# Pick masks, basis values and message sums of a spline loop in PSUM

### Which function is being tuned?

```python
def _L2_gnn_ref(x, edge_attr, weight, edge_index):
    bu = _tent_basis(edge_attr[:, 0], k1)          # k1 = k2 = 4
    bv = _tent_basis(edge_attr[:, 1], k2)
    basis = (bu[:, :, None] * bv[:, None, :]).reshape(-1, k1 * k2)
    xj = x[edge_index[1]]
    w2 = weight.reshape(k1 * k2, f_in, f_out)      # 32 x 32 each
    msg = basis[:, 0:1] * (xj @ w2[0])
    for k in range(1, k1 * k2):
        msg = msg + basis[:, k:k + 1] * (xj @ w2[k])
    out = jax.ops.segment_sum(msg, edge_index[0], num_segments=n_nodes)
    return out
...
x = _layernorm(x + _L2_gnn_ref(x, edge_attr_2, L2_gnn_weight, edge_index), axis=-1)
```

### What was edited?

Three tensors of the spline loop that stood in SBUF now stand in PSUM: the pick masks of a turn (`pick_bits`, bank 5), the messages of each slot (`messages(c)` in place of `prod`, banks 6 and 7), and the basis values of a turn, which are copied to bank 7 at its head (`turn_basis`, one more VectorE instruction a turn). VectorE and ScalarE read and write them there. Ahead of the loop VectorE waits until ScalarE has copied out what the stage before left in those banks.

```diff
@@ -221,7 +221,6 @@
         cell_i = attr[:, :, :].rearrange("p t d -> p (t d)")[:, 0:T].bitcast(I32)
         src_f = sb("src_f", [NP, T])
         codes = sb("codes", [NP, SLOTS, LS])
-        pick_bits = sb("pick_bits", [NP, SLOTS, LS, PICKS], I32)
         nodes16 = sb("nodes16", [NP, N], F16)
         lot_i = sb("lot_i", [P, LOTS], I32)
         lot_f = sb("lot_f", [NP, LOTS])
@@ -476,6 +475,14 @@
         assert LS * PICKS * 3 * D <= N == LS * LOTS * NP and PICKS * 3 * D <= BANK
         assert 2 * SLOTS * LS * CORNERS * D + LS * NA <= 2 * at and 2 * LS * YROW <= at
 
+        turn_basis = ps[0:NP, 7, 0:CORNERS * L].rearrange("p (t k) -> p t k", k=CORNERS)
+        pick_bits = ps[0:NP, 5, 0:L * PICKS].bitcast(I32).rearrange("p (s t k) -> p s t k", s=SLOTS, k=PICKS)
+
+        def messages(c):
+
+            bank, at = (6, c * LS * D) if c < 3 else (7, CORNERS * L + (c - 3) * LS * D)
+            return ps[0:NP, bank, at:at + LS * D].rearrange("p (t f) -> p t f", f=D)
+
         with nc.Block() as block:
 
 
@@ -1193,7 +1200,7 @@
 
                     for c in range(SLOTS):
                         act.wait_ge(slot_used, slots_n.up())
-                        nc.scalar.activation(parts[:, c, :, 0:D], prod[:, c * LS:(c + 1) * LS, :], ACT.Copy)\
+                        nc.scalar.activation(parts[:, c, :, 0:D], messages(c), ACT.Copy)\
                             .then_inc(high_made, 1)
 
                 high_parts()
@@ -2022,19 +2029,21 @@
 
                     vec.wait_ge(scan_stored[b], len(ORDER[:-1]) * SLOT * ((CH + 1 - b) // 2))
                 slot_n = [Count() for c in range(SLOTS)]
+                vec.wait_ge(group_copied, 6 * len(GROUPS) + len(SPLINE_ORDER))
 
                 def spline_turn(t0, first):
                     if not first:
                         vec.wait_ge(slot_picked, summed.at())
                     vec.tensor_scalar(codes[:, :, :].rearrange("p s t -> p (s t)"), src_f[:, bass.ds(t0, L)], 1.0,
                                       None, ALU.mult)
-                    vec.tensor_scalar(pick_bits[:, :, :, :].rearrange("p s t k -> p (s t) k"),
+                    vec.tensor_scalar(turn_basis, basis[:, bass.ds(t0, L), :], 1.0, None, ALU.mult)
+                    vec.tensor_scalar(pick_bits.rearrange("p s t k -> p (s t) k"),
                                       pick_of[:, :, bass.ds(t0, L)].rearrange("p k t -> p t k"), -1.0, None,
                                       ALU.mult).then_inc(vec_done, 1)
                     settle()
                     for c in range(SLOTS):
                         slot = slots[0:NP, c, :].rearrange("p (t k f) -> p t k f", k=CORNERS, f=D)
-                        msg = prod[:, c * LS:(c + 1) * LS, :]
+                        msg = messages(c)
                         high, mid, low = (parts[:, c, :, i * D:(i + 1) * D] for i in range(3))
 
                         def one_hot(t):
@@ -2043,7 +2052,7 @@
                                               nodes16[:, 0:LOTS * NP], codes[:, c, t:t + 1], None, ALU.is_equal)
 
                         vec.wait_ge(slot_in[c], slot_n[c].up(SLOT * LS))
-                        vec.tensor_tensor(slot, slot, over(basis[:, bass.ds(t0 + c * LS, LS), :], D), ALU.mult)\
+                        vec.tensor_tensor(slot, slot, over(turn_basis[:, c * LS:(c + 1) * LS, :], D), ALU.mult)\
                             .then_inc(vec_done, 1)
                         summed.up()
                         if not first:
```

### What does the profiler show before the change?

How to read it: one execution, slowest core, us unless ns; L and a number is a source line. 1 busy time by engine, 2 the same in 40 slices (tenths; PEclk the granted TensorE clock), 3 DMA queues, 4 the chain that set the end, 5 groups by cost and what they waited for, 6 DMA issues and landing times.

```text
span 2473.3 us, 51102 instructions
## 1 busy us (share of the span) xinstructions
PE 1919.3 (78%) x20474; PEld 1696.9 (69%) x20474; DVE 1784.1 (72%) x4218; ACT 923.5 (37%) x1017; POOL 1706.5 (69%) x1620
## 2 busy tenths in 40 slices
PE   2788886369994899967899945887888876789990
PEld 2788786369993899957889923554555543789990
DVE  7699999365653456535999877877878787588776
ACT  1477877334453255523455541000000000345553
POOL 6777774457775677755677745777777774667774
PEclk7888988589997899968999967999999998899995
DMA  6234432212221222204212232111111111422220
GB/s 225 83 118 135 132 119 94 74 45 76 75 61 46 61 68 68 68 24 173 68 55 67 56 118 100 51 48 47 49 47 49 49 48 29 174 68 61 68 58 21
DMA packets 84657, 189.99 MB, mean 77 GB/s; under 512 B 32016, under 2 KB 50776, under 8 KB 80706
## 3 DMA queue, kind: packets, MB, share of 16 engines
q1 hardware_dynamic: 32802, 134.36, 14.9%
q0 software_dynamic: 51744, 54.17, 10.1%
HBM read 108.02 MB, written 80.41 MB: 76 GB/s over the span
## 4 chain that ended last, share of the span: by engine, by line
PE 33%; POOL 26%; DVE 19%; issue 12%; ACT 6%; DMA 3%; ACTq 0%; POOLq 0%; DVEq 0%; SPq 0%
PE ps L787 32%; POOL edges_d L669 19%; POOL agg L669 4%; POOL rows L669 3%; DVE edges_d L1498 3%; DVE rows L1273 3%; DVE edges_d L1572 2%; DVE bigT L1572 2%; ACT scan L1082 1%; DVE bigT L1643 1%; POOL starts_dram L672 1%; DMA starts_dram<-scan 1%; DVE edges_d L1643 1%; DVE smallT L1246 1%; DVE agg L1246 1%
## 5 line engine op out<-in xcount | busy, mean ns | idle before, releaser
L669 POOL DMA_INDIRECT edges_d<-tab_y_dram,attr x425 | 447.7, 1053 | 155.6 <-issue 129.2
L787 PE MATMUL ps<-nodes,edges_d 125*128 125x160 bf16 x7140 | 498.9, 234 | 60.3 <-DVE nodes L1540 39.0
L787 PEld LDWEIGHTS ps<-nodes,edges_d 125*128 125x128 bf16 x7140 | 498.6, 98 | 60.9 <-DVE nodes L1540 39.4
L669 POOL DMA_INDIRECT rows<-tab_cheb_dram,src_i x374 | 382.3, 1022 | 148.5 <-issue 113.0
L787 PE MATMUL ps<-nodes,aggn 125*128 125x180 bf16 (+2 forms) x3546 | 388.7, 242 | 93.5 <-issue 39.7
L857 PE MATMUL ps<-edges_d,scan 125*125 125x480 bf16 x1700 | 375.9, 380 | 109.2 <-DVE edges_d L2068 109.2
L857 PEld LDWEIGHTS ps<-edges_d,scan 125*125 125x125 bf16 x1700 | 234.5, 141 | 250.6 <-DVE edges_d L2068 113.7
L787 PE MATMUL ps<-nodes,agg 125*128 125x180 bf16 (+2 forms) x3564 | 334.0, 242 | 56.9 <-DVE rows L1273 56.8
L787 PEld LDWEIGHTS ps<-nodes,aggn 125*128 125x128 bf16 x3546 | 287.2, 100 | 98.5 <-issue 59.6
L787 PEld LDWEIGHTS ps<-nodes,agg 125*128 125x128 bf16 x3564 | 281.8, 100 | 61.8 <-DVE rows L1273 49.9
L669 POOL DMA_INDIRECT rows<-tab_dram,src_i x209 | 242.7, 1161 | 69.2 <-issue 62.2
(11 more groups left out here) (382 smaller groups left out, 3107.3 us busy)
## 6 DMA issues: line engine op xcount, KB each, us to landing
src<-srcT_dram SPq DMA_DIRECT2D x70, 437.5 KB
scan_dram<-scan SPq DMA_DIRECT2D x17, 1700.0 KB
scan_dram<-scan SPq DMA_DIRECT2D x34, 425.0 KB
scanD_dram<-scan SPq DMA_DIRECT2D x34, 400.0 KB
tab_y_dram<-edges_d SPq DMA_DIRECT2D x5, 1920.0 KB, 6.0
starts_dram<-scan SPq DMA_DIRECT2D x2, 3400.0 KB, 13.8
edges_d<-tab_y_dram,attr POOLq DMA_INDIRECT x425, 2.5
src<-srcT_dram SPq DMA_DIRECT2D x18, 375.0 KB
```

Source lines behind the costliest of these rows:

```text
L669: pool.indirect_dma_start(o, None, table, bass.IndirectOffsetOnAxis(index, 0)).then_inc(s, SLOT)
L787: ins = pe.matmul(column_ps(name, i), hots_[b][lot][:, i * NP:i * NP + P], parts_[:, part, at:at + PICKS * w], start=(lot == 0 and part == 0),
```

### How fast was the old version?

| what | before |
|---|---|
| median of 3 runs | 2456.57 us (2452.24 to 2459.41) |
| the profiled execution, its own time | 2474.99 us |
| its span in the trace | 2473.3 us |
| TensorE matmul busy over the span | 1919.3 us (78%) |
| VectorE busy | 1784.1 us (72%) |
| GpSimd busy | 1706.5 us (69%) |
| ScalarE busy | 923.5 us (37%) |
| mask step of the spline loop, first and last start | 1510.0 and 2080.7 us |
| GpSimd, VectorE and matmuls busy, 1870 to 2000 us | 100.75, 104.92 and 106.47 of 130 us |

### What happened to the run time?

New time over old: 0.9945, so faster.

The changed kernel takes 2445.36 us (median of 7 runs, 2440.66 to 2447.02) against 2458.22 us (7 runs, 2452.24 to 2463.13): a ratio of 0.9945, 95% interval 0.9933 to 0.9957, or 12.9 us less. The forecast was 2425 us; the time lies 0.6 us inside the upper end of its range, which is owed to the width of the range and not to the gain that was forecast.

The account below looks back on a forecast made before the run. GpSimd's 425 gathers of 1.36 us were taken to bound the spline loop, 577 us. Of 46 us of lengthening 37 would go, lowered to 32 us for additions catching gathers, giving 2425 us, range 2407 to 2446.

Parts of the forecast that it names:

- gathers set the pace of the spline loop: Spline loop: 425 GpSimd gathers at 1.36 us each, 577 us, about the whole loop; VectorE has slack.
- VectorE steps with two SBUF inputs lengthen a gather that meets them: Spline loop: such steps hold up what a gather reads in SBUF; mean 0.11 us longer, 46 us over 425 gathers.
- 32 us out of 46 us of lengthening: Forecast gain in the spline loop: of 46 us of gather lengthening 37 us go, taken as 32 us.
- four fifths: Share of blocking time removed by a PSUM operand in five of seven steps a slot, by their lengths: 37 of 46 us.
- that addition catching more: Additions of corners, left in SBUF, may catch a gather they used to miss; gain taken as 32 us, not 37.
- a PSUM operand costs VectorE little: VectorE steps in the loop: 800 elements with a PSUM operand took 983 ns against 844 ns for 640 from SBUF.
- the extra copy of basis values: One more VectorE instruction once a turn, claimed to fall into VectorE's slack.
- the way seen to a slower kernel: Mask step and differences slow on PSUM: VectorE 7.2 us a slot, above 6.8, giving 2491 us; slower overall had chance 0.05.

### Why was the prediction right in its direction and too large?

The main cause of the measured 12.9 us: VectorE steps that read two tensors from SBUF hold GpSimd's gathers (indirect DMAs of 125 table rows each) for less time, 17.1 us where it was 30.2 in an execution of ordinary length. The loop fell from 560.4 to 547.2 us, by as much as the gain. By the count of held gathers the mask step gave most of it: it held one gather for 0.13 us in nearly every slot (five gathers; the loop has 85 slots), 83 times and 11.1 us in all, and with the masks in PSUM it holds none. The long holds by the basis product, 3 in that execution, go too (1.8 us), and 0.9 us under the difference steps. The first addition of corners holds about as much as it did (16.3 us, then 17.1). This count is not what each part is worth alone: with only the basis values moved, the mask step still held 11.0 us, and the kernel was 11.8 us faster all the same, because the first addition's hold fell to 9.2 us.

- That gathers set the pace of the spline loop, and a shorter gather shortens it: right. VectorE still waited 85 us for rows afterwards, and with the upper corners in PSUM too and the one-hots left out after the first turn, so that hardly a gather was held, the loop took 530.2 us, which is 424 steps of 0.946 us for a gather and 0.304 us of issue.
- That VectorE steps with two SBUF inputs lengthen a gather that meets them: right. With the masks alone in PSUM the mask step held no gather, with the basis values alone the product held none, and with the upper corners there too the additions held none. The Trainium skill, page "SBUF — State Buffer", section "Who interferes with whom", says that such an instruction contends with a GpSimd instruction that reads SBUF; the traces agree: of the gathers that started 0.05 to 0.2 us after the product, all took 0.94 or 0.95 us with one of its operands in PSUM, and all took 1.46 to 1.60 us with both in SBUF. But it is not only such steps: VectorE's one-hot compares, with one SBUF tensor, held gathers for 13.8 us once no step with two was left. That it is the gather's list of rows which waits was argued and not tested.
- The step that failed is the size of what could be won: the forecast took 32 us out of 46 us of lengthening. The 46 us were read from one execution of 2475 us, 17 us above the median. A second trace of the same kernel, at 2461 us, has 30 us, with 3 gathers over 1.4 us instead of 23. At the forecast's own four fifths, the missing 16 us are 13 of the 19 us between the gain of 32 us that was forecast and the 12.9 measured. Against the execution that the 46 us came from, the loop of the changed kernel is 28.7 us shorter, close to the forecast.
- The share of four fifths that would go, taken from the lengths of the steps, was the second error. What counts is which step a gather meets, and gathers come at nearly the same points of every slot. In the ordinary execution the steps that the change gives a PSUM operand held 14 of 30 us, under a half (in the first trace it was 34 of 46, near the four fifths); the first addition, which stays, held the rest. The prediction allowed for that addition catching more, and took off 5 us; it had to take off more from a smaller sum: 17.1 us stayed, not 14.
- The parts do not add up. Masks alone brought 10.8 us, basis values alone 11.8 us, the whole change 12.9. The start of a slot's work hangs on a landed gather, and that work then holds later gathers, so a hold that is removed shifts the gathers into the next one. With the basis values alone in PSUM the first addition held 9.2 us, with the masks moved too it held 15.7 us.
- That a PSUM operand costs VectorE little, and the extra copy of basis values nothing: right. The product took 821 ns against 844, part of which was waiting beside a gather, and the mask step 1,404 against 1,408. VectorE did not become the slower of the two, which was the way seen to a slower kernel. The messages' part of the change brought no gain: with them back in SBUF the kernel took 2441.5 us, a ratio within the interval of the change's.

### What carries over to other kernels?

Where one engine holds up another's instructions, count the instructions that are held and under which step, each with its excess; a share by busy time does not tell who is met. Where the two engines also wait for each other's results, expect a removed hold to be paid back in part at the next step that can hold, until all such steps are gone. And compare the profiled execution's own time with the median before a sum is taken from its rows: 17 us of 2475 was as large as the whole effect.

### What did the runs show of the hardware that was not expected?

A VectorE step with a single SBUF tensor (and one column of scalars) holds gathers too: the one-hot compare, 625 elements of f16 to bf16 in 0.38 us, held 64 gathers for 13.8 us once the others were out of the way, and with the one-hots left out a gather took 0.946 us on average. The Trainium skill, page "SBUF — State Buffer", section "Who interferes with whom", says that a `tensor_scalar` can enter a two-port mode when its operands meet the conditions, and can then contend with GpSimd. The 0.38 us, against 0.82 us for 640 elements of the product, fit a faster mode; which mode it was, the traces do not show.

It works in the other direction as well. In the two traces of the kernel before, 60 of 170 products took 0.83 to 0.90 us instead of 0.82 or 0.83, all of them beside a gather that started from 0.03 us before to 0.044 us after them and itself took 0.94 or 0.95 us; with the basis values in PSUM every product took 0.82 us wherever the gather started. The one-hots show the like: in the changed kernel two of each slot took 0.58 and 0.52 us instead of 0.38, starting about 0.4 us before the end of a gather; with the products of the upper two corners in PSUM too, where the gathers fall elsewhere, none did, and the mean of a one-hot was 379 ns instead of 445. For the one-hots no run isolated this.

One program ran its loop in 560.4 us in one execution and in 575.9 us in another, with the same instructions. Whether a gather started up to 0.044 us or at least 0.046 us after VectorE's product decided between 0.94 and 1.60 us, and the longer loop had 23 slots of the second kind, the other 3.
